# State-space convolution and gated low-rank experts: the sines ahead of the row's copy, another order in the first tile, the last tile in pieces

## The diff under test

In every step ScalarE does the sines and the next arguments ahead of the row's copy. The row is kept on all 128 partitions (`k_sb`), and the first head's block is read from partition 0, the second's from partition 64. In the first tile ScalarE makes the arguments, the row is made before the corrections of two (formerly four) early weight chunks, four of the other weights (formerly five) are queued ahead of the blocks, and the convolution's two halves are done apart. The first step takes the third tile's arguments earlier and interleaves transposes and products. The last tile has its own product order and ends in three pieces, of 512, 256 and 256 columns, whose stores are issued from two queues.

```diff
-        k_sb = sb("k_sb", [1, HT, KROW])
+        k_sb = sb("k_sb", [P, HT, KROW])
...
+        ENDS = [(out_ps[:, 0, :], slice(0, HALF)), (out_ps[:, 1, 0:HALF // 2], slice(HALF, HALF + HALF // 2)),
+                (h_ps[:, 0, 0:HALF // 2], slice(HALF + HALF // 2, D))]
+
+        HALVES = [(out_ps[:, half, :], slice(half * HALF, (half + 1) * HALF)) for half in range(2)]
...
-        EARLY = [FIRST_B + c for c in (4, 5, 6, 7)]
-        MIDST = [FIRST_B + c for c in (3, 2, 1, 0)]
+        EARLY = [FIRST_B + c for c in (4, 5)]
+        MIDST = [FIRST_B + c for c in (6, 7, 3, 2, 1, 0)]
         LATE = list(range(FIRST_B))
 
-        HIGH = EARLY + LATE[:3] + MIDST + LATE[3:]
-
-        REST_PS = [turn_ps, out_ps, turn_ps, out_ps]
+        HIGH = EARLY + MIDST + LATE
+
+        REST_PS = [turn_ps, out_ps]
...
-                    row = k_sb[:, i, :]
+                    row = k_sb[i * B:i * B + 1, i, :]
...
-            for i in range(5):
+            for i in range(4):
                 load_weights(i)
             load_near(0, first=True)
-            for i in range(5, FIRST_B):
+            for i in range(4, FIRST_B):
...
-                    for half in range(2):
-                        sp.wait_ge(s_o, 2 * t + half + 1)
-                        columns = slice(half * HALF, (half + 1) * HALF)
-                        for i in range(HT):
-                            sp.dma_start(rows(out, t, i)[:, columns], x_in[i * B:(i + 1) * B, columns]).then_inc(s_out, 16)
+                    for n, (_, columns) in enumerate(ENDS):
+                        sp.wait_ge(s_o, 2 * t + n + 1)
+                        sp.dma_start(rows(out, t, 0)[:, columns], x_in[0:B, columns]).then_inc(s_out, 16)
...
-                act.wait_ge(s_sine, t)
+                if not (isinstance(t, int) and t == 0):
+                    act.wait_ge(s_sine, t)
...
-                act.activation(k_sb[:, :, PAD:PAD + P], source[0:1, :, :], ACT.Copy).then_inc(s_kcopy, 1)
+                act.activation(k_sb[:, :, PAD:PAD + P], source, ACT.Copy).then_inc(s_kcopy, 1)
...
-            split_weights(EARLY[0])
             act.wait_ge(s_rates, 1)
             act.activation(tanh_half[:, :], rates[:, :], ACT.Tanh, scale=0.5).then_inc(s_tanh, 1)
             decays(0)
@@ -363,25 +366,23 @@
             act.wait_ge(s_turns, 1)
             act.activation(sin_half[:, :], turns[:, :], ACT.Sin, scale=PI).then_inc(s_sins, 1)
             act.activation(sin_full[:, :], turns[:, :], ACT.Sin, scale=TWO_PI).then_inc(s_sins, 1)
+            theta(0)
+            split_weights(EARLY[0])
             sines(0)
+            split_weights(EARLY[1])
+            whole_in(0, in_ps)
+            copy_k(0)
             act.wait_ge(s_far, 1)
             act.activation(far_sin[:, :, :], far_turn[:, :, :], ACT.Sin, scale=TWO_PI).then_inc(s_farwave, 1)
             theta(1)
-            whole_in(0, in_ps)
-            split_weights(EARLY[1])
             low_weights(0)
-            split_weights(EARLY[2])
-            copy_k(0)
             low_weights(1)
-            split_weights(EARLY[3])
-            low_weights(2)
-            low_weights(3)
-            for i in LATE[:3] + MIDST[:2]:
+            for i in MIDST[:2]:
                 split_weights(i)
             sines(1)
+            decays(1)
             theta(2)
-            decays(1)
-            for i in MIDST[2:] + LATE[3:6]:
+            for i in MIDST[2:] + LATE[:2]:
                 split_weights(i)
 
             def step(t, conv=True, prep=True, table=True, first=False, last_table=False):
@@ -393,6 +394,8 @@
                 act.activation(exp_rest[:, :], rest_b[:, :], ACT.Exp, bias=neg_max[:, :]).then_inc(s_exp, 1)
                 if first:
                     copy_k(1, k_ps_1)
+                    for i in LATE[2:4]:
+                        split_weights(i)
                 elif conv:
                     high_near(t + 1)
                     high_z(t + 1)
@@ -401,11 +404,11 @@
                     act.activation(g_hi[:, 4 * bank:4 * bank + 4, :].rearrange("p c n -> p (c n)"), turn_ps[:, bank, :],
                                    ACT.Copy).then_inc(s_ghi, 1)
                 if first:
-                    for i in LATE[6:]:
-                        split_weights(i)
+                    decays(2)
                     sines(2)
                     theta(3)
-                    decays(2)
+                    for i in LATE[4:]:
+                        split_weights(i)
                 if prep:
                     high_out(t + 2)
                     high_in(t + 2)
@@ -414,11 +417,13 @@
                         high_y(t + 1, i)
                 if prep:
                     high_x(t + 2)
-                    copy_k(t + 2)
                 if table:
                     sines(t + 3)
                     if not last_table:
                         theta(t + 4)
+                if prep:
+                    copy_k(t + 2)
+                if table:
                     decays(t + 3)
 
             step(0, first=True)
@@ -429,6 +434,9 @@
             step(TILES - 3, table=False)
             step(TILES - 2, prep=False, table=False)
             step(TILES - 1, conv=False, prep=False, table=False)
+            for n, (_, columns) in enumerate(ENDS):
+                act.wait_ge(s_o, 2 * (TILES - 1) + n + 1)
+                act.dma_start(rows(out, TILES - 1, 1)[:, columns], x_in[B:HT * B, columns]).then_inc(s_out, 16)
 
         @block.vector
         def _(dve):
@@ -502,7 +510,7 @@
...
-                at_zero = k_sb[0:1, :, PAD]
+                at_zero = k_sb[:, :, PAD]
...
-            dve.wait_ge(s_turns, 1)
-            for i in range(HT):
-                dve.scalar_tensor_tensor(out=args[:, i], in0=grid[:, :].unsqueeze(1).to_broadcast([P, 2, W]), scalar=turns[:, i:i + 1],
-                                         in1=phases[:, :, :], op0=ALU.mult, op1=ALU.add).then_inc(s_theta, 2)
...
-            link(dve.scalar_tensor_tensor(out=fi[:, :], in0=whole[:, 0, :], scalar=-1.0, in1=whole[:, 1, :], op0=ALU.mult, op1=ALU.subtract))
+            fraction = mark(dve.scalar_tensor_tensor(out=fi[:, :], in0=whole[:, 0, :], scalar=-1.0, in1=whole[:, 1, :], op0=ALU.mult, op1=ALU.subtract))
+            arguments(0)
+            after(fraction)
             dve.tensor_tensor(out=fr[:, :], in0=fr[:, :], in1=den, op=ALU.mult)
...
-            link(dve.tensor_tensor(out=ei[:, :], in0=tmp[1][:, 0, :], in1=tmp[1][:, 1, :], op=ALU.add))
+            weight = mark(dve.tensor_tensor(out=ei[:, :], in0=tmp[1][:, 0, :], in1=tmp[1][:, 1, :], op=ALU.add))
+            make_powers(0)
+            after(weight)
...
+
...
+            dve.tensor_tensor(out=far_turn[:, :, :], in0=far[:, :, :], in1=whole[:, :, :], op=ALU.subtract).then_inc(s_far, 1)
+            add_skip(0)
             dve.wait_ge(s_farwave, 2)
...
-            states(0, range(1, 2))
-            add_skip(0)
-            states(0, range(2, 5))
+            states(0, range(1, 5))
...
-            def add_rows(t, half):
-                columns = slice(half * HALF, (half + 1) * HALF)
-                dve.wait_ge(s_down, 2 * t + half + 1)
-                dve.scalar_tensor_tensor(out=x_in[:, columns], in0=out_ps[:, half, :], scalar=gate_scale[:, :],
+            def add_rows(t, n, pieces=HALVES):
+                psum, columns = pieces[n]
+                dve.wait_ge(s_down, 2 * t + n + 1)
+                dve.scalar_tensor_tensor(out=x_in[:, columns], in0=psum, scalar=gate_scale[:, :],
                                          in1=x_in[:, columns], op0=ALU.mult, op1=ALU.add).then_inc(s_o, 1)
 
...
+                arguments(2)
+                low_weights(MIDST[4])
                 first_states(1)
+                states(1, range(1, 2))
                 add_skip(1)
-                states(1, range(1, 3))
+                low_weights(MIDST[5])
                 gate_part(0, 2)
-                states(1, range(3, 5))
                 low_gated(0, 0)
+                states(1, range(2, 4))
                 low_gated(0, 1)
-                states(1, range(5, FED))
-                arguments(2)
+                states(1, range(4, FED))
                 make_powers(2)
...
+                if last:
+                    for n in range(len(ENDS)):
+                        add_rows(t, n, ENDS)
+                    return
...
-            def whole_near_0():
-                pe.wait_ge(s_t, 16 * HT)
-                pe.wait_ge(s_blo, 2 * len(EARLY))
-                for n in range(2):
-                    columns = slice(n * HALF // 2, (n + 1) * HALF // 2)
-                    for i in range(HT):
-                        last = pe.matmul(conv_0[n][:, i, :, :], t_lo[:, i, :].bitcast(F32), xt_in[:, i, columns],
-                                         start=i == 0, stop=False, skip_group_check=True)
-                last.then_inc(s_near, 1)
+            def whole_near_0(n):
+                columns = slice(n * HALF // 2, (n + 1) * HALF // 2)
+                for i in range(HT):
```

(96 more changed lines are left out.)

## What the kernel has to compute

```python
y = L0_cond_ref(x, length, ...)      # H=64 heads, N=64 states, B=64 rows, L=1024
    u_m    = x * (arange(L) < length[:, None])[:, None, :]
    A      = -exp(log_A_real) + 1j * A_imag;  dt = exp(log_dt);  dtA = A * dt[:, None]
    Cs     = (C[..., 0] + 1j * C[..., 1]) * (exp(dtA) - 1) / A
    kernel = 2 * einsum('hn,hnl->hl', Cs, exp(dtA[:, :, None] * arange(L))).real
    y      = (causal convolution of u_m with kernel, by FFT) + u_m * D[:, None]
    return y * mask
out = L0_ffn_ref(y, A, B, Wr)        # K=64 experts, TOPK=16, RANK=16, D=1024
    scores = y @ Wr.T;  top 16 of 64, softmax over them -> G (zero elsewhere)
    h      = einsum('nd,krd->nkr', y, A)
    out    = einsum('nkr,kdr->nd', h * G[:, :, None], B) * 2.0
return x + out                       # float32, (64, 64, 1024)
```

## Where the time went without the edit

| what | before |
|---|---|
| time, median of 3 | 999.04 us |
| profiled execution: time, span | 997.6 us, 995.8 us |
| granted TensorE clock, mean | 0.995 |
| TensorE busy | 933.1 us (94%) |
| VectorE busy | 693.2 us (70%) |
| ScalarE busy | 392.7 us (39%) |
| one loop tile, 499.60 to 529.20: TensorE busy | 28.41 us of 29.60 |
| last output add on VectorE | 991.77, 0.75 us |

### One profiled run, no edit

The page is one execution under the profiler, slowest core; times in us unless marked ns, Lnnn a source line. Parts: engine busy times, 40 slices in busy tenths (PEclk is TensorE's granted clock), DMA queues, the critical chain, the costliest instruction groups (busy, mean ns, idle before and its releaser), DMA issues.

```text
span 995.8 us, 15699 instructions
## 1 busy us (share of the span) xinstructions
PE 933.1 (94%) x4772; PEld 817.2 (82%) x4772; DVE 693.2 (70%) x2443; ACT 392.7 (39%) x685; POOL 2.0 (0%) x12
## 2 busy tenths in 40 slices
PE   4899799999999999999999999999999999999998
PEld 2566688888888888888888898888898888888897
DVE  7668856876666786666787666687666688667642
ACT  5653334343444334344434344424334433343210
POOL 0000000000000000000000000000000000000000
PEclk9999999999999999999999999999999999999999
DMA  6622322223322223322222332222332222333111
GB/s 211 216 49 48 69 48 47 64 47 68 68 47 47 64 51 64 68 55 42 63 66 47 68 68 40 53 65 47 68 68 47 47 64 47 68 68 68 28 34 52
DMA packets 27983, 63.60 MB, mean 64 GB/s; under 512 B 5184, under 2 KB 13504, under 8 KB 27968
## 3 DMA queue, kind: packets, MB, share of 16 engines
q1 hardware_dynamic: 27696, 63.29, 30.2%
q10 hardware_dynamic: 272, 0.13, 0.0%
HBM read 42.43 MB, written 16.78 MB: 59 GB/s over the span
## 4 chain that ended last, share of the span: by engine, by line
PE 43%; DVE 28%; ACT 15%; issue 10%; DMA 1%; DVEq 1%; ACTq 1%; SPq 0%
PE out_ps L928 18%; DVE z L542 7%; PE out_ps L932 6%; DVE swapped L537 5%; DVE part L535 5%; ACT L314 4%; ACT L308 3%; PE turn_ps L950 3%; DVE x_in L743 2%; ACT decay L314 2%; DVE hg L723 2%; ACT turned L308 2%; ACT args L303 2%; PE h_ps L928 2%; ACT args L304 2%
## 5 line engine op out<-in xcount | busy, mean ns | idle before, releaser
L928 PE MATMUL out_ps<-b_hi,g_hi 128*128 128x512 f32 x512 | 203.1, 397 | 0.2 <-ACT g_hi L401 0.2
L928 PE MATMUL out_ps<-b_lo,g_hi 128*128 128x512 f32 x512 | 201.2, 393 | 0.0
L928 PE MATMUL h_ps<-a_hi,y_hi 128*128 128x384 f32 x480 | 163.3, 340 | 0.0
L928 PE MATMUL h_ps<-a_lo,y_hi 128*128 128x384 f32 x480 | 161.6, 337 | 0.0
L479 DVE TENSOR_TENSOR powers<-turned,decay 128x520 f32<-128x520 f32 x32 | 22.4, 701 | 158.4 <-ACT decay L314 156.8
L932 PE MATMUL out_ps<-b_hi,g_lo 128*128 128x512 f32 x512 | 127.3, 391 | 0.0
L932 PEld LDWEIGHTS out_ps<-b_hi,g_lo 128*128 128x128 f32 x512 | 96.1, 188 | 21.2
L928 PEld LDWEIGHTS out_ps<-b_lo,g_hi 128*128 128x128 f32 x512 | 96.3, 188 | 19.4
L928 PEld LDWEIGHTS out_ps<-b_hi,g_hi 128*128 128x128 f32 x512 | 96.3, 188 | 19.3 <-ACT g_hi L401 0.5
L743 DVE SCALAR_TENSOR_TENSOR x_in<-out_ps,gate_scale,x_in 128x512 f32<-128x512 f32 x64 | 47.9, 748 | 80.1 <-PE out_ps L932 80.0
L542 DVE SCALAR_TENSOR_TENSOR z<-swapped,step_other,part 128x64 f32<-128x64 f32 x384 | 92.5, 282 | 11.4
(11 more groups left out here) (198 smaller groups left out, 1535.7 us busy)
## 6 DMA issues: line engine op xcount, KB each, us to landing
xt_in<-in_xt SPq DMA_DIRECT2D x32, 512.0 KB, 3.3
x_in<-in_x SPq DMA_DIRECT2D x64, 256.0 KB, 3.7
out<-x_in SPq DMA_DIRECT2D x62, 256.0 KB, 3.1
b_in<-in_b_t SPq DMA_DIRECT2D x8, 512.0 KB, 8.5
a_in<-in_a_t SPq DMA_DIRECT2D x8, 512.0 KB, 7.5
t_lo<-k_sb SPq DMA_DIRECT2D x64, 64.0 KB, 5.4
out<-x_in SPq DMA_DIRECT2D x4, 128.0 KB, 2.3
a_in<-in_wr_t SPq DMA_DIRECT2D x1, 256.0 KB, 9.3
```

Of the source, the lines that this page charges most:

```text
L928: pe.matmul(o, hi[:, c, :], moving[:, c, columns], start=first and c == order[0] and moving is w_hi, stop=False)
```

## Expected

TensorE was taken to set the time through most of the span, with a wait for VectorE's gated product in nearly every tile. Loop, start and last tile summed as 999.0 - 33 - 5 - 1 = 960 us, range 951 to 969.

## Measured

Change in run time: -4.2%.

The changed kernel takes 957.85 us (median of 4 runs, 956.56 to 958.82), the kernel before beside it 999.23 us (998.63 to 1001.46). The ratio is 0.958, with a 95% interval of 0.956 to 0.960: 41 us less. The forecast was 960 us. The profiled spans differ by less, 38.8 us (995.8 - 957.0): the profiled execution of the changed kernel was the slowest of its four (958.82 us), and the one of before, at 997.6 us, lay under its median.

A forecast was written before the change was run, and what follows sets the result against it.

The forecast's parts named there:

- The cause of the gain: Loop tiles: TensorE waits 1.19 us for a chain from ScalarE's row copy; sines and next arguments fit ahead in idle time.
- The wait would go whole: Loop tiles: powers near 496.1 instead of 499.7, chain starting roughly 2.5 to 3 us earlier, covering the 1.19 us wait twice.
- 33 us, as 28 tiles at 1.19: Loop: TensorE's wait of 1.19 us saved in each of 28 tiles, 33 us in all.
- 5 us net at the start: Start: kernel row's blocks land some 5 us earlier, the third tile's earlier arguments keep that lead; 5 us net.
- VectorE's load in the first full step: First full step: heavy on VectorE, it may take back part of the start's lead; no separate size given.
- 1 us at the end: Last tile: done in pieces, it shortens the last add and store by about 1 us.
- The slower side: Loop: copy behind sines and fills releases VectorE no earlier, 29.6 us stays; 1002 us; slower by over 0.2%: chance 0.02.
- The 3 us feared for the first tile's arguments: First tile, within the slower case: arguments filled by ScalarE in series cost some 3 us.

## Review

### Why the prediction was right, and where its terms were off

**The cause of the gain: right.** It was said that TensorE waited in nearly every tile for a chain that began with ScalarE's copy of the kernel row, and that the sines and next arguments would fit ahead of that copy, in idle time. With this order alone put into the kernel before, the time went from 998.12 to 962.91 us and the tile from 29.60 to 28.17 us. With the order alone taken out of the changed kernel it was 993.98 us and the tile 29.61 us, with 30.8 us of TensorE waits back. So the main cause is the order of two groups of ScalarE instructions: about 35 us of the 41, and 34 of the 38.8 us between the profiled spans. The first and last tile together brought 4 to 5 us.

**The wait would go whole: right.** The powers were forecast near 496.1 in place of 499.7, 2.6 us behind the copy; they come 2.44 us behind it, where it was 6.17. From 130 us on TensorE shows no wait any more. VectorE's second add is then released by TensorE, as said. There was slack: with the powers moved back to 3.97 us behind the copy (sines ahead of it, arguments behind) the tile stayed at 28.16 us and the kernel took 957.11 us.

**33 us, as 28 tiles at 1.19: right in sum, its factors off.** Call a tile's gate the moment at which VectorE starts on its gates (`neg_max`). From the fourth gate to the last the changed kernel gained 34.8 us (821.1 us before, 786.3 after), and the kernel with only the order changed gained the same 34.8. Forecast and result are so close because two errors of opposite sign nearly cancelled, which is luck. A tile gained 1.44 us. The listed idle time begins where the last product ends by the profile. In an unbroken row, though, the next instruction starts before that end: the eight last products began at 508.72 before and the transposes behind them at 511.49, 2.77 us later, and in the changed kernel at 491.42 and 492.83, 1.41 us. That is 1.36 us for a wait listed as 1.19. Another 0.07 us lay in the first transposes and the first product, which took 0.41 and 0.33 us to the next start and now 0.36 and 0.31. The Trainium skill, "TensorE: Matmul & The Clock Gate", section "Step-by-step: what each phase is for", says the drain of one matmul overlaps the fill of the next. The trace agrees: products of 384 columns, listed with 0.34 us, start every 0.18 us. Against that, the number of tiles was too high: the wait is there 26 times between 130 and 960 us. And at the end, where no tables are made any more, VectorE caught up before the change too: the intervals between its gates, 29.60 us until then, fell to 27.71 and 27.27, where they are 28.16 us now. Of the lead at the gates, 38.9 us in the 29th tile, 1.3 was given back by the last.

**5 us net at the start: mis-sized, it was 3 to 4, and the new order took most of that back.** With the loop's order taken out of the changed kernel its profiled execution led the one of before by 3.1 us at the third gate and by 3.9 at the fourth (115.52 and 146.46, against 118.59 and 150.34).

The forecast took the 5 us from the kernel row's blocks landing that much earlier. They did, near 24.7 us in place of 29.9. But TensorE's first product on them started only 1.9 us earlier, at 28.06 us in place of 29.92, released by ScalarE's correction of an early weight chunk (`b_lo`). That wait was not in the forecast. Another gain was not in it either: from this product to the first one on the convolution's result it was 5.3 us and is 2.7 (29.92 to 35.21, 28.06 to 30.77). Before, TensorE had idled 3.25 us for the blocks, ran at a mean granted clock of 0.57 from 30 to 34 us and idled 0.96 us behind it; after, the clock is 1.00 and that idle time is gone. No run took these apart. At the first gate the changed kernel was 3.6 us ahead (43.92 against 47.48).

What might take some back was, in the forecast, VectorE's load in the first full step. It missed a cost of the new order itself: in the first step the sines wait for arguments that VectorE makes late, the row's copy stands behind them, and TensorE idles 3.15 us for it. At the third gate two executions of the changed kernel were 0.3 us behind and 0.4 ahead (118.91 and 118.18). With the copy ahead of the sines in this step alone it was 3.7 us ahead (114.89), and the kernel took 955.38 us, against 957.95 us on the same chip. Between the third gate and the fourth the changed kernel won 3.1 us, but there the kernel with only the order changed won 2.9 us as well, so that is the loop's gain.

**1 us at the end: right, 1.2.** From the last tile's gate to the end it was 24.36 us before (971.44 to 995.8) and is 23.14 after (933.86 to 957.0). The last add is 0.48 us on 256 columns in place of 0.75 on 512, and from its end to the end of the span it is 2.6 us and was 3.3.

**The slower side did not come.** It was that the row's copy, behind sines and arguments, would release VectorE no earlier. In the loop it was close in one respect: the last of the arguments ends 0.03 us before the copy starts. But the copy was not late by it: it started 0.40 us behind the start of the row's last product, as before. And with the powers a further 1.5 us behind the copy, when only the sines were ahead of it, the tile kept its length. The 3 us feared for the first tile's arguments on ScalarE did not come either: the first gate was 3.6 us earlier.

### What to carry to other kernels

When the engine that sets the time shows the same short wait in every iteration, follow it back through the queues to the first instruction that waited, and ask what stands behind that instruction without needing it: here ready sines stood behind a copy. Such a move pays until the wait is gone and no more, so multiply the wait, taken from start to start and not from the listed idle time, by the iterations that show it. Look apart at the first iteration, where the work moved ahead may not be ready yet: there the same order made a new wait.

### What was not expected of the hardware

The same idle time of TensorE cost different amounts. In the first step, after 3.15 us of idleness 16 products took 7.28 us in one execution and 6.24 in another of the same kernel; after 3.13 us in the same kernel with the loop's order put back they took 4.54 us at full clock. The four runs of the changed kernel went down from 958.82 to 956.56 us as their mean granted clock rose from 0.993 to 0.996. In five more runs on another chip it was less clear: 957.95 and 958.36 us at 0.993, 957.93 and 958.19 at 0.995, and 957.03 at 0.996.

A table load of ScalarE cost 1.32 us in all, from the end of one instruction to the start of the next: the copy ended at 504.78, the load took 504.80 to 506.08, and the exponentials began at 506.10. The Trainium skill, "ScalarE: Activation LUTs", section "What ACT_TABLE_LOAD costs", has about 1283 ns for the load and about 1380 ns of drain on top, 2.66 us for each switch. The first figure agrees; the second did not show here, and the measurement decides.
